# Shorter filling products around two group norms, and GpSimd gating four units during the second one

**Trace summary.** How to read it: one execution, slowest core, us unless ns; L and a number is a source line. 1 busy time by engine, 2 the same in 40 slices (tenths; PEclk the granted TensorE clock), 3 DMA queues, 4 the chain that set the end, 5 groups by cost and what they waited for, 6 DMA issues and landing times.

```text
span 478.3 us, 12276 instructions; the slowest of 8 cores (468.8 to 478.3 us)
## 1 busy us (share of the span) xinstructions
PE 407.2 (85%) x4778; PEld 311.0 (65%) x4778; DVE 375.2 (78%) x945; ACT 276.9 (58%) x574; POOL 279.8 (59%) x243
## 2 busy tenths in 40 slices
PE   0686666997988799899998999988979998998993
PEld 0265554332333688677786898777768788993893
DVE  2899998687999764787769991799949986897495
ACT  0145763464767566677786354766737673343595
POOL 0599792420624729999800480588938851982197
PEclk9999797897999579999999999999979999998997
DMA  7999991299998518566957700555345407407835
GB/s 216 331 340 342 343 310 70 88 228 358 289 314 290 193 34 318 176 201 206 298 167 250 264 31 1 179 178 172 132 145 177 145 39 172 97 1 204 235 133 219
DMA packets 48752, 94.28 MB, mean 197 GB/s; under 512 B 18740, under 2 KB 35510, under 8 KB 41016
## 3 DMA queue, kind: packets, MB, share of 16 engines
q1 hardware_dynamic: 27448, 72.54, 47.2%
q10 hardware_dynamic: 21248, 20.97, 13.6%
HBM read 68.34 MB, written 25.17 MB: 196 GB/s over the span
## 4 chain that ended last, share of the span: by engine, by line
PE 61%; DVE 10%; ACT 6%; issue 4%; DMA 3%; POOL 2%; ACTq 2%; POOLq 0%; DVEq 0%
PE ps L609 18%; PE ps L634 11%; PE ps L624 8%; DVE arena L935 6%; PE ps L681 6%; PE ps L592 5%; PE ps L582 5%; DMA arena<-x 3%; PE ps L562 3%; POOL arena L555 2%; ACT arena L845 2%; ACT arena L842 2%; ACTq L853 1%; PE ps L743 1%; DVE arena L1006 1%
## 5 line engine op out<-in xcount | busy, mean ns | idle before, releaser
L493 POOL TENSOR_TENSOR arena<-arena 128x512 f32<-128x512 f32 x126 | 153.3, 1234 | 153.2 <-DVE arena L953 76.8
L609 PE MATMUL ps<-arena 64*64 64x128 f32 (+1 forms) x2560 | 116.6, 287 | 7.4 <-issue 6.5
L609 PEld LDWEIGHTS ps<-arena 64*64 64x64 f32 (+1 forms) x2560 | 93.6, 151 | 19.9 <-issue 14.4
L781 ACT ACTIVATE arena<-ps 128x512 f32<-128x512 f32 x96 | 57.4, 598 | 57.4 <-PE ps L609 50.1
L1001 DVE TENSOR_TENSOR arena<-ps,arena 128x512 f32<-128x512 f32 x80 | 54.8, 686 | 37.6 <-ACT arena L781 36.2
L773 ACT ACTIVATE arena<-ps 128x512 f32<-128x512 f32 x128 | 75.9, 595 | 3.7 <-PE ps L582 2.2
L986 DVE TENSOR_TENSOR arena<-arena 128x512 f32<-128x512 f32 x73 | 71.7, 992 | 0.5 <-POOL arena L493 0.3
L681 PE MATMUL ps<-arena 128*128 128x512 f32 x128 | 64.6, 652 | 5.8 <-ACT arena L845 5.5
L935 DVE BATCH_NORM_STATS2 arena<-arena 128x6 f32<-128x128 f32 x256 | 53.6, 281 | 11.9 <-DMA arena<-z 11.9
L496 POOL TENSOR_TENSOR arena<-arena 128x512 f32<-128x512 f32 x55 | 59.6, 1084 | 4.3
L634 PE MATMUL ps<-arena 128*128 128x128 f32 x512 | 58.2, 276 | 2.6 <-DVE arena L1001 1.4
(11 more groups left out here) (123 smaller groups left out, 456.4 us busy)
## 6 DMA issues: line engine op xcount, KB each, us to landing
arena<-z SPq DMA_DIRECT2D x24, 1024.0 KB, 6.8
arena<-x SPq DMA_DIRECT2D x16, 1024.0 KB, 21.3
x_cols<-arena ACTq DMA_DIRECT2D x16, 512.0 KB, 4.3
x_rows<-arena ACTq DMA_DIRECT2D x16, 512.0 KB, 5.6
arena<-x_cols SPq DMA_DIRECT2D x8, 1024.0 KB, 6.1
arena<-x_rows SPq DMA_DIRECT2D x8, 1024.0 KB, 5.1
sg_d<-arena ACTq DMA_DIRECT2D x16, 256.0 KB, 4.7
arena<-x_cols SPq DMA_DIRECT2D x16, 256.0 KB, 6.7
```

Of the source, the lines that this page charges most:

```text
L493: pool.tensor_tensor(x, x, factor_ap(unit, shift_p, shift_3, shift_x), ALU.add).then_inc(shifted, 1)
L609: ins = pe.matmul(o, x, w, start=True, stop=True)
L781: act.activation(dst, src, ACT.Sigmoid).then_inc(sig, 1)
```

**Old kernel.**

| | before |
|---|---|
| time, median of 3 runs | 479.42 us (479.09 to 480.71) |
| time of the profiled execution | 480.09 us |
| span of its cores | 468.8 to 478.3 us |
| mean granted TensorE clock of its cores | 0.941 (the slowest core) to 0.976 |
| PE busy | 407.2 us (85%) |
| DVE busy | 375.2 us (78%) |
| ACT busy | 276.9 us (58%) |
| POOL busy | 279.8 us (59%) |

**Task.**

```
def _gn(v, G=32, eps=1e-05):            # groups: 8 whole columns of the last axis
    B_, H_, W_, C_ = v.shape
    g = v.reshape(B_, H_, W_, G, C_ // G)
    m = jnp.mean(g, axis=(1, 2, 4), keepdims=True)
    s = jnp.var(g, axis=(1, 2, 4), keepdims=True)
    return ((g - m) / jnp.sqrt(s + eps)).reshape(v.shape)

# L0: 4x4 windows of rearranged pixels, mixed by a 16x16 matrix, put back
# L1, on z1 = _gn(x):
a, b_, c = _ln(z1), _ln(z2), _ln(z3)    # over 64 channels, pixels (256, 256)
z12 = _lin(a, l1) * sigmoid(_lin(a, g1))
z13 = _lin(a, l2) * sigmoid(_lin(a, g2))
p2  = _lin(b_, l3) * sigmoid(_lin(b_, g3))
p3  = _lin(c, l4) * sigmoid(_lin(c, g4))
t1 = jnp.einsum('bikc,bkjc->bijc', p2, z12)
t2 = jnp.einsum('bikc,bjkc->bjic', p3, z13)
z = jax.nn.elu(sigmoid(_lin(a, g5)) * _lin(_ln(t1 + t2), l5))

x = x + _L0(_gn(x))                     # x: (2, 64, 256, 256) float32
x = x + _L1(_gn(x), z2, z3)
```

**Patch.**

- `keep_clock` multiplies 128 columns a time, no longer 512.
- New fillings stand in TensorE's program: 8 products once the statistics of 14 of the 16 chunks of x are taken and 8 once those of 15 are, 3 and 7 around the group means of the first norm, 2 after each of eight late slots of the mix, and 5 between the mix and the projections behind it. Those ahead of the last stage go from 4, 5 and 4 to 6, 7 and 6.
- In the second norm VectorE no longer gates between the steps. For the units 16 to 19 of p2 ScalarE copies the linear half from PSUM (`copy_linear`, as it did for the first 16) and GpSimd gates them (`gate_copied`); VectorE goes on with unit 20. The product of the second group mean and ScalarE's root move back by one and two units.
- The statistics of the two last chunks of p2 are taken 2 and 4 slots of the mix earlier, and the norm of the last one is no longer after the mix. ScalarE runs one Sigmoid on a spare element late in the mix.

```diff
--- before.py
+++ after.py
@@ -280,7 +280,7 @@
         MIX_WB = [3, 2, 0, 1]
         GN_STATS = CHUNKS_SET // 2
-        MIX_STATS = {GN_STATS + 1: 13, GN_STATS + 2: 22, GN_STATS + 3: MIXSLOTS - 1}
+        MIX_STATS = {GN_STATS + 1: 13, GN_STATS + 2: 20, GN_STATS + 3: MIXSLOTS - 5}
         BY_DVE = [UNITS_SET + e for e in (6, 7)]
         DVE_SCALES = [UNITS_SET + e for e in range(12, UNITS_SET, 3)]
@@ -292,6 +292,8 @@
         Z3_IN_TRIANGLE = range(Z3_IN_B + 2, CHUNKS_SET)
         ROOT_3_AFTER, TURN_AFTER = 6, (8, 9)
+        LIN_UNITS = UNITS_SET // 2 + 4
         last_p2 = CHUNKS_SET - 1
         s_order = [0, 1, 2, 3, *(("x", k) for k in X_S), *range(4, last_p2), *range(CHUNKS_SET, 2 * CHUNKS_SET),
@@ -496,6 +498,12 @@
                         pool.tensor_tensor(x, x, factor_ap(unit, rstd_p, rstd_3, rstd_x), ALU.mult).then_inc(pool_scaled, 1)
 
+                def gate_copied(u):
+                    pool.wait_ge(lin_r, u + 1)
+                    shape = [[C * UNIT, 2], [UNIT, C], [1, UNIT]]
+                    pool.tensor_tensor(p2_out(u), view(lin[u % 2], 0, shape), view(sg[u % 2], 0, shape),
+                                       ALU.mult).then_inc(gated, 1)
+
                 half = UNITS_SET // 2
                 for u in range(half // 2):
                     normalize(u)
@@ -505,11 +513,14 @@
                         normalize(u + half // 2)
                     elif u >= CHUNK_UNITS + 2 and u + half // 2 - 2 < half:
                         normalize(u + half // 2 - 2)
-                    pool.wait_ge(lin_r, u + 1)
-                    shape = [[C * UNIT, 2], [UNIT, C], [1, UNIT]]
-                    pool.tensor_tensor(p2_out(u), view(lin[u % 2], 0, shape), view(sg[u % 2], 0, shape),
-                                       ALU.mult).then_inc(gated, 1)
-                for unit in range(half, 4 * UNITS_SET):
+                    gate_copied(u)
+
+                for unit in range(half, UNITS_SET):
+                    normalize(unit)
+                pool.wait_ge(st_A, 32 * len(X_A))
+                for u in range(half, LIN_UNITS):
+                    gate_copied(u)
+                for unit in range(UNITS_SET, 4 * UNITS_SET):
                     if unit not in BY_DVE:
                         normalize(unit)
@@ -559,7 +570,7 @@
                 def keep_clock(n, b):
                     for _ in range(n):
-                        pe.matmul(bank[b], ident, view(ident, 0, [[0, UNIT], [1, P]]), start=True, stop=True)
+                        pe.matmul(bank[b][:, 0:P], ident, ident, start=True, stop=True)
                 def group_mean(x, o, n):
@@ -598,7 +609,7 @@
                     at, free = slot_banks(g)
                     pe.wait_ge(evac, unit + 1)
-                    wait(pe, lin_r if unit < UNITS_SET // 2 else gated, free)
+                    wait(pe, lin_r if unit - 2 < LIN_UNITS else gated, free)
                     parts = ((0, slice(0, C)), (1, slice(C, P)), (0, slice(C, P)), (1, slice(0, C)))
                     for t in range(UNIT):
                         for h, px in parts if by_halves(unit) else ((0, slice(0, P)), (1, slice(0, P))):
@@ -660,8 +671,13 @@
                     if u + 2 < UNITS_SET // 2:
                         turn(u + 2)
                     project(u)
+                for k, n in ((NXCHUNK - 2, 8), (NXCHUNK - 1, 8)):
+                    pe.wait_ge(x_bn, 4 * k)
+                    keep_clock(n, 7)
                 group_mean(view(x_mv, 0, [[2, WB]]), 0, 1)
+                keep_clock(3, 7)
                 group_mean(gq[:, 0:WB], WB, 2)
+                keep_clock(7, 7)
                 pe.wait_ge(gn_in, 3)
                 pe.matmul(bank[small_bank][:, 2 * WB:3 * WB], fcw, gq[:, WB:2 * WB], start=True, stop=True).then_inc(gn_mm, 1)
@@ -680,8 +696,12 @@
                         x = xr[k][:, (2 * b + part) * BANK:(2 * b + part + 1) * BANK]
                         ins = pe.matmul(ps[:, at:at + BANK], mix_w[k // PER_WB + WB // 2 * b], x, start=True, stop=True)
                     ins.then_inc(mixed, 1)
+                    if MIXSLOTS - 10 <= m < MIXSLOTS - 2:
+                        keep_clock(2, 0)
                     if m >= MIXSLOTS - 2:
                         turn(half + m - MIXSLOTS + 2)
+                pe.wait_ge(x1_r, MIXSLOTS - 2)
+                keep_clock(5, 7)
                 for u in range(half, UNITS_SET):
                     turn(u + 2)
@@ -691,7 +711,7 @@
                     project(u)
                     if u == half:
                         group_mean(gq[:, 0:WB], 3 * WB, 4)
-                    if u == half + 1:
+                    if u == half + 2:
                         group_mean(gq[:, 0:WB], 4 * WB, 5)
                 for e in range(2, 8):
@@ -714,11 +734,11 @@
                 pe.wait_ge(gated, ALL_SLOTS)
                 triangle(B, channel_major, A, channel_major, z_2)
                 pe.wait_ge(z_2, NTRI)
-                keep_clock(4, small_bank)
+                keep_clock(6, small_bank)
                 pe.wait_ge(sq_r, NTRI)
-                keep_clock(5, small_bank)
+                keep_clock(7, small_bank)
                 pe.wait_ge(u_var, 1)
-                keep_clock(4, small_bank)
+                keep_clock(6, small_bank)
 
                 for k in range(STEPS + 2):
@@ -855,15 +875,20 @@
                     for n in MIX_STATS:
                         if m == MIX_STATS[n]:
                             root(n)
+                            if n == last_p2:
+
+                                act.activation(spare[:, 0:1], eps, ACT.Sigmoid)
                     if m >= MIXSLOTS - 2:
                         copy_turned(half + m - MIXSLOTS + 2)
                 for u in range(half, UNITS_SET):
-                    if u == half + 2:
+                    if u == half + 4:
                         act.wait_ge(gn_var, 2)
                         act.activation(t_a, t_b, ACT.Sqrt).then_inc(gn_root, 1)
                     sigmoid(u)
+                    if u < LIN_UNITS:
+                        copy_linear(u)
                     copy_turned(u + 2)
                 for e in range(2, 8):
                     copy_turned(UNITS_SET + e)
@@ -1112,35 +1137,29 @@
                 link(dve.tensor_tensor(view(mu, 0, of_wb), m_means, view(bias_x, 0, all_h), ALU.add))
                 link(dve.tensor_reduce(s1, view(mu, 0, of_wb), AXIS.X, ALU.add))
                 dve.tensor_scalar(gq[:, 0:WB], s1, 1.0 / ROWWIN, None, ALU.mult).then_inc(gn_in, 1)
-                p_norm_of(last_p2)
+                dve.wait_ge(gn_mm, 4)
+                link(dve.tensor_copy(gm, bank[small_bank][:, 3 * WB:4 * WB]))
+                link(dve.tensor_tensor(view(t_a, 0, of_wb), view(mu, 0, of_wb), view(gm, 0, all_h), ALU.subtract))
+                link(dve.tensor_tensor(t_a, t_a, t_a, ALU.mult))
+                link(dve.scalar_tensor_tensor(view(t_a, 0, of_wb), m_squares, 1.0 / C, view(t_a, 0, of_wb),
+                                              ALU.mult, ALU.add))
+                link(dve.tensor_reduce(s1, view(t_a, 0, of_wb), AXIS.X, ALU.add))
+                dve.tensor_scalar(gq[:, 0:WB], s1, 1.0 / ROWWIN, None, ALU.mult).then_inc(gn_in, 1)
+
+                dve.wait_ge(gn_mm, 5)
+                link(dve.tensor_scalar(s1, bank[small_bank][:, 4 * WB:5 * WB], EPS, EPS, ALU.add, ALU.mult))
+                dve.scalar_tensor_tensor(view(t_b, 0, of_wb), m_squares, 1.0 / C, view(s1, 0, all_h),
+                                         ALU.mult, ALU.add).then_inc(gn_var, 1)
+                dve.wait_ge(gn_root, 2)
+                dve.reciprocal(rstd_x[:, 0:NPX // 2], t_a[:, 0:NPX // 2])
+                fourth = [[SLOT_H, NPX // 2 // SLOT_H], [1, SLOT_H // 2]]
+                dve.reciprocal(view(rstd_x, NPX // 2, fourth), view(t_a, NPX // 2, fourth))
+                dve.tensor_tensor(shift_x, t_a, mu, ALU.subtract).then_inc(norm_r, 1)
+                dve.wait_ge(norm_r, 1)
                 dve.wait_ge(st_A, 32 * len(X_A))
-                for u in range(half, UNITS_SET):
-                    if u == half:
-                        dve.wait_ge(gn_mm, 4)
-                        link(dve.tensor_copy(gm, bank[small_bank][:, 3 * WB:4 * WB]))
-                        link(dve.tensor_tensor(view(t_a, 0, of_wb), view(mu, 0, of_wb), view(gm, 0, all_h), ALU.subtract))
-                        link(dve.tensor_tensor(t_a, t_a, t_a, ALU.mult))
-                        link(dve.scalar_tensor_tensor(view(t_a, 0, of_wb), m_squares, 1.0 / C, view(t_a, 0, of_wb),
-                                                      ALU.mult, ALU.add))
-                        link(dve.tensor_reduce(s1, view(t_a, 0, of_wb), AXIS.X, ALU.add))
-                        dve.tensor_scalar(gq[:, 0:WB], s1, 1.0 / ROWWIN, None, ALU.mult).then_inc(gn_in, 1)
-                    if u == half + 2:
-
-                        dve.wait_ge(gn_mm, 5)
-                        link(dve.tensor_scalar(s1, bank[small_bank][:, 4 * WB:5 * WB], EPS, EPS, ALU.add, ALU.mult))
```

(14 more changed lines are left out.)

**Forecast.** The prediction took TensorE to bound the chain of waits in three places, most at the fill ahead of the last stage. 6 + 4 + 2.5 - 1 = 11.5 us off 479.4 gave 468.0 us, between 463.0 and 473.5.

**Effect.** The kernel now needs 1.5% less time.

The ratio to the kernel before is 0.9849, with a 95% interval of 0.9805 to 0.9894. The whole change, run again later beside the kernel before, gave 0.9842 (0.9784 to 0.9901).

The account below looks back on a forecast made before the run.

Parts of the forecast that it names:

- the 11.5 us of the sum: Whole kernel: 6 us ahead of the last stage, 4 at the second norm, 2.5 at the first, less 1 in the mix.
- The prediction's 6 us: Fill ahead of the last stage: 38 narrow passes end near 438.5 to 439 us, taking away 6 us.
- Its case that the clock stays at half and costs 1.5 us: Fill ahead of the last stage: if the clock stays at half, the gain is 4.5 us, not 6.
- 5 us had been reckoned at full clock: Fill ahead of the last stage: 38 passes of 128 columns at 0.13 us each, about 5 us at full clock.
- the last stage does not start at half clock: Rival: thin fills lose the clock, TensorE waits ahead of z12, the 6 us are given back: 482 us; slower 0.03.
- 4 us from the second norm: Second norm to z12: full clock and VectorE's uninterrupted norm give 5 us, 4 of them likely to survive in z12.
- a gain of up to 1 us: Second norm: VectorE's uninterrupted norm and the statistics moved ahead of it give perhaps 1 us more.
- 2.5 us were forecast: First norm: faster first two mix slots and small steps give 3.5 us, less 1 where fills outlast VectorE's replies.
- 1 us was charged: Mix: 16 more products take TensorE some 4 us while VectorE is nearly full too; 1 us lost.

**Why the time fell by 7 us, and not by the 11.5 us of the sum.**

**The main cause.** TensorE's fillings ahead of the last stage stood in the critical path, and made narrow they stand in it no more. Before, 26 passes of 512 columns took 13.12 us on the slowest core, and TensorE could not begin the last stage's transposes until they were through, though VectorE's first scaled piece was done 6.6 us earlier. After, 38 passes of 128 columns take 6.14 us, and the transposes begin with that piece. From the second triangle's last product to the first transpose the distance is 8.7 us on the cores, where it was 13.5 us in the median and 15.2 us on the slowest. With these fillings changed alone the ratio is 0.990 (0.9862 to 0.9938); with them put back in the full change it is 1.0019 (0.9989 to 1.0049), where the full change has 0.9849. So the gain in time needs this part. The prediction's 6 us for it held: 6.5 us on the slowest core (15.2 less 8.7), 4.8 us in the median. Its case that the clock stays at half and costs 1.5 us did not come up, since the narrow fillings end before VectorE's piece is there even with the clock at 0.57 for part of them (from 432 to 435 us). They took 6.14 us, where 5 us had been reckoned at full clock, and the clock is at 1.00 again from 435 us on, so the last stage does not start at half clock either.

**What the rest is worth.** The mean span of the eight cores shows it better than the time, which is set by the one slowest core. Before, this mean is 475.9 us on both chips that the parts ran on. With the fillings ahead of the last stage alone it is 470.4 us, 5.5 us less. The fillings at the first norm, in the mix and behind it take off another 4.5 us under the old order of gating and statistics (465.9 us). The new order without them costs 2.0 us (472.4 us). The three add up to 8.0 us, and the whole change measured 7.9 us (468.0 us): it costs 2.1 us against the same kernel with the old order. With the old fillings put back ahead of the last stage the mean is 474.6 us, still 1.3 us under that of before, but the slowest core is no earlier (480.1 us, before 479.3 us), and the time shows nothing.

**The step that missed: 4 us from the second norm.** The prediction reckoned that TensorE at full clock, and VectorE freed from gating, would bring z12 4 us nearer. From the first mix product to z12's first product the kernel needs 117.5 and 117.0 us in two traces after, 116.8 us before: nothing. Three things stood against the gain.

1. The root came late. It had been moved back behind unit 19 in ScalarE's fixed order. Counted from the last mix product, VectorE had the variance after 15.3 and 14.1 us (medians over the cores in the two traces), before after 16.6 us; the root started after 19.2 and 18.3 us, before after 16.7 us. So the norm was ready earlier and its root came later. On one core VectorE had the variance ready at 166.97 us, ScalarE stood idle for TensorE's product of unit 19 until 168.89 us, and the root started at 171.78 us; VectorE waited 5.47 us for it (3.2 to 5.5 us on all sixteen cores of the two traces). Its first gating came behind the rest of the norm at 175.59 us, and TensorE, which needs that gating to go on, stood idle in between. With the root one unit earlier and nothing else altered, VectorE's wait was 0.7 us on all eight cores, the distance to z12 fell to 114.4 us, the mean span from 468.0 to 465.1 us, and the ratio to 0.9783 (0.9754 to 0.9813), against 0.9842 (0.9784 to 0.9901) for the full change on the same chip. This wait ate most of what was expected.
2. The clock was not held through the norm. On the slowest core it was granted at 0.67, 0.76, 1.00 and 0.60 of full in the four stretches of 6 us from 156 us on, where before it had been 0.50, 0.50, 0.59 and 1.00. The last fall came with TensorE idle for 3.45 us in 12 us. Projections of 2.0 us, the half-clock length, appear at 176 us, where before all were at 1.1 us by then. By the Trainium skill, TensorE: Matmul & The Clock Gate, section "What's actually happening", the throttled state is the default and activity releases it. The trace agrees as far as this fall behind the idle time goes. The earlier root did not mend this on every core: with it, five cores needed 41.6 to 42.4 us from the last mix product to z12's first, and three, where the clock was at half for 10 us or more of that stretch and for 3.4 us on the five, needed 46.2 to 48.8 us.
3. Moving the statistics costs the mix. The prediction counted this move as a gain of up to 1 us and gave it no price. From the start of slot 20 to that of slot 31, the last of the 32 that are counted from 0, the kernel before takes 22.6 us (22.5 to 23.6 us on its cores); with the new order and without the fillings in the mix it is 25.2 us (24.8 to 25.8 us). VectorE is nearly full there (busy 28.1 of the 30 us from 122 to 152 us on the slowest core of before), and the statistics of one more chunk now fall into these slots. The work was moved, not taken away, and 2.6 us are paid for it ahead of the norm.

**The first norm: 2.5 us were forecast, and more came, but the end of the mix took it back.** The products of the first two mix slots took 3.89 us in place of 6.61 us, as forecast. From the group mean to the third mix slot it is 8.8 us (10.3 us in the second trace) in place of 13.4 us: 3.1 to 4.6 us less. The next eighteen slots take as long as before, 40.8 and 40.6 us against 40.1 us, so most of the lead is still there at slot 20. On the slowest core two transfers stand in the chain of waits between 93 and 109 us, but they do not eat it, since they fall into these eighteen slots. It goes in the slots from 20 to 31, which take 25.3 and 25.2 us in place of 22.6 us, the cost of the moved statistics told above.

**The mix's own cost.** For the sixteen products in the late slots 1 us was charged. With all the fillings and the old order, the slots from 20 to 31 took 24.2 us (23.6 to 25.2 us on the cores), without the fillings 22.5 us: 1.7 us. With the moved statistics they took 25.2 us without the fillings and 25.2 to 25.3 us with them, so the two costs do not add. That VectorE is then the limit, and that TensorE does the fillings while it waits, fits this but was not shown.

**The fillings at the norms are not worthless.** With all the fillings and the old order of gating the ratio is 0.9815 (0.9741 to 0.9889), against 0.990 (0.9862 to 0.9938) with the last stage's fillings alone. The intervals overlap, but the mean span does not: 465.6 to 466.1 us in three executions, against 469.9 to 470.9 us in four on the same chip. In the traces the gain stands at three places. The stretch from the group mean to the third mix slot is 3.2 us shorter, that from the last mix product to z12 0.7 us, and the two triangles with what lies between them 1.9 us (158.8 against 160.7 us); the slots from 2 to 20 are 1.2 us longer and those from 20 to 31 1.7 us.

**What stays open.** Nothing of the change stands in the stretch from the first triangle to the end of the second, yet it is 158.8 to 160.3 us in the five traces with fillings at the norms and 160.7 to 163.1 us in the three without. Two of those three kernels have the same code up to there and differ by 2.4 us, so part of it can be chance. But the clock differs too: 78 to 88 us into this stretch it fell to half on 15 of the 24 cores without these fillings, and on none of the 40 cores with them. How they act that far behind them was not tried. Also open is why the cores drift apart. In the four kernels with both these fillings and the new order, the cores differ by 5.4 to 7.2 us between the last mix product and z12; in the four others, by 1.8 to 3.0 us. The slowest core sets the time, so this hides part of the gain.

**How the ScalarE part adds up.** The root needs another function table than the sigmoids around it, and two loads of 1.28 us each stand around it. By the Trainium skill, ScalarE: Activation LUTs, section "What ACT_TABLE_LOAD costs", the load takes about 1283 ns, and a drain of about 1380 ns goes with it. The trace agrees with the first. It doesn't show the second here: the copy ahead of the load ended at 170.47 us, the load began at 170.49 us and ended at 171.77 us, and the root started at 171.78 us.

**What to carry to other kernels.**

A filling in an engine's fixed program is work on the path as soon as it outlasts what it waits beside: read the end of the filling against the end of the step that it bridges, and make it of small pieces, so that it can end with that step. When a helper engine's steps are moved to free another, look for the one small step (here a root) that now stands behind an unrelated wait in its engine's order. Work that is moved ahead of a wait has a price where it lands: look at the engine that has to do it there, and put the price into the sum. When a stage keeps its length although its start got shorter, cut it into pieces before naming what holds it. And where the time is that of the slowest of eight cores, look at the mean of their spans too: it told parts of 2 us apart here, which the time did not.

**What was not expected of the hardware.**

- One kernel's eight cores differ by 5 to 15 us in span within one execution (463.8 to 470.6 us after, 457.1 to 472.1 us with the root moved), on the same work, and which core is last changes from run to run. In seven of the eight traces the stretch in which they differ most is from the start of the mix to z12. The time is that of the last core, so a part's worth on the slowest core (6.5 us) and in the median (4.8 us) need not agree.
- The last stage, from its first transpose to the end, took a median of 33.3 to 33.5 us over the cores in all eight traces, whatever the clock had done ahead of it.
